# Decoder layer: feed-forward values turned by a transfer, attention's output product from rounded parts, attention's norm a tile ahead

**Trace summary.** How to read it: one execution, slowest core, us unless ns; L and a number is a source line. 1 busy time by engine, 2 the same in 40 slices (tenths; PEclk the granted TensorE clock), 3 DMA queues, 4 the chain that set the end, 5 groups by cost and what they waited for, 6 DMA issues and landing times.

```text
span 1281.8 us, 33139 instructions
## 1 busy us (share of the span) xinstructions
PE 1206.6 (94%) x11283; PEld 1010.7 (79%) x11315; DVE 996.5 (78%) x2476; ACT 702.8 (55%) x1588; POOL 830.9 (65%) x1466
## 2 busy tenths in 40 slices
PE   3789999999999999999999999999999999999864
PEld 3678888888888888888888888888888888888743
DVE  3676788888778888877888887788888778878555
ACT  3565556655555665555566555556555555655432
POOL 3576666667666666766666676666667666666541
PEclk7799999999999999999999999999999999999986
DMA  8300000000000000000000000000000000000000
GB/s 275 113 13 14 14 10 19 16 12 16 16 12 8 16 16 12 16 16 11 9 16 16 12 16 16 10 10 16 16 12 16 16 9 12 12 14 14 6 5 9
DMA packets 30646, 28.64 MB, mean 22 GB/s; under 512 B 7696, under 2 KB 28944, under 8 KB 30352
## 3 DMA queue, kind: packets, MB, share of 16 engines
q1 hardware_dynamic: 27680, 28.11, 6.9%
q10 hardware_dynamic: 2928, 0.03, 0.1%
HBM read 23.93 MB, written 4.19 MB: 22 GB/s over the span
## 4 chain that ended last, share of the span: by engine, by line
PE 87%; DVE 4%; POOL 3%; issue 3%; ACT 2%; DMA 1%; POOLq 0%; DVEq 0%; ACTq 0%; SPq 0%
PE bank L1325 18%; PE bank L1415 17%; PE bank L1244 5%; PE bank L1407 5%; PE bank L1385 5%; PE bank L1298 4%; PE bank L1253 4%; PE bank L1216 2%; PE bank L1440 2%; PE bank L1338 2%; PE bank L1435 2%; PE bank L1453 2%; PE bank L1233 2%; PE bank L1395 2%; PE bank L1217 2%
## 5 line engine op out<-in xcount | busy, mean ns | idle before, releaser
L1325 PE MATMUL bank<-xcT,wq 128*128 128x128 f32 x2048 | 236.2, 276 | 1.6 <-ACT xcT L658 1.6
L1325 PEld LDWEIGHTS bank<-xcT,wq 128*128 128x128 f32 x2048 | 231.1, 192 | 6.2 <-issue 2.0
L1415 PE MATMUL bank<-wo,oT 128*128 128x256 f32 x1024 | 231.4, 379 | 0.0
L1415 PEld LDWEIGHTS bank<-wo,oT 128*128 128x128 f32 x1024 | 190.0, 190 | 23.4
L887 DVE SCALAR_TENSOR_TENSOR xc<-bank,cw,xc 128x124 f32<-128x124 f32 (+2 forms) x576 | 163.7, 339 | 15.1 <-ACT xc L628 8.4
L673 ACT ACTIVATE qT<-bank,bqT 128x128 f32<-128x128 f32 x384 | 109.4, 368 | 47.4 <-PE bank L1325 47.0
L1039 DVE SCALAR_TENSOR_TENSOR h<-h,bank 128x512 f32<-128x512 f32 x64 | 44.0, 687 | 81.7 <-ACT h L712 81.7
L429 POOL TENSOR_TENSOR rq<-rq,minus_half 128x16 f32<-128x16 f32 x32 | 93.1, 2909 | 7.8 <-DVE rq L983 7.8
L441 POOL TENSOR_TENSOR pr<-pr,mask 128x512 f32<-128x512 f32 x64 | 82.9, 1316 | 14.0 <-DVE pr L990 14.0
L451 POOL TENSOR_TENSOR pr<-pr,mx 128x512 f32<-128x512 f32 x64 | 65.4, 1043 | 40.1 <-DVE mx L1002 40.1
L996 DVE TENSOR_REDUCE mx<-pr 128x8 f32<-128x512 f32 x64 | 43.9, 686 | 55.7 <-POOL pr L441 55.7
(11 more groups left out here) (224 smaller groups left out, 3075.7 us busy)
## 6 DMA issues: line engine op xcount, KB each, us to landing
x_in<-in_x SPq DMA_DIRECT2D x32, 128.0 KB, 2.0
c_in<-in_ctx SPq DMA_DIRECT2D x32, 128.0 KB, 2.0
x_m<-in_x SPq DMA_DIRECT2D x32, 128.0 KB, 2.0
out<-x SPq DMA_DIRECT2D x32, 128.0 KB, 1.7
wq<-in_L_xattn_Wq SPq DMA_DIRECT2D x1, 2048.0 KB, 14.2
wo<-in_L_xattn_Wo SPq DMA_DIRECT2D x1, 2048.0 KB, 12.4
w_in<-in_L_attn_W_in SPq DMA_DIRECT2D x1, 1024.0 KB, 6.3
qT<-in_L_ffn_w_gate SPq DMA_DIRECT2D x1, 1024.0 KB, 10.7
```

The lines of the kernel that those rows point to most:

```text
L1325: last = mm(x_Qbank[g][:, (n % 4) * P:(n % 4 + 1) * P], wq[:, c, n * HD:(n + 1) * HD], xcT[:, c, :], start=(c == 0), stop=(c == DC - 1))
L1415: last = mm(X1[:, 0:D], oT[:, n, :, :], wo[:, n, :], start=(n == 0), stop=(n == NH - 1))
```

**Timings so far.**

| | before |
|---|---|
| median of 3 runs | 1284.77 us |
| the profiled execution's own time | 1283.53 us |
| its span | 1281.8 us |
| mean granted TensorE clock | 0.979 |
| TensorE busy | 1206.6 us (94%) |
| VectorE busy | 996.5 us (78%) |
| GpSimd busy | 830.9 us (65%) |
| ScalarE busy | 702.8 us (55%) |
| chain that ended last, on TensorE | 87% |

**Task.**

```python
x = x + _L0_attn_ref(_layernorm(x), ...)              # state-space block (called m_ in the kernel)
x = x + _L0_xattn_ref(_layernorm(x), ctx, mask, ...)  # cross attention (x_)
x = x + _L0_ffn_ref(_layernorm(x), ...)               # feed-forward (f_)
# cross attention
q = rmsnorm((h @ Wq + bq), qn_w)   # 16 heads of 128
k = rmsnorm((e @ Wk + bk), kn_w); v = e @ Wv + bv     # 4 heads of 128, repeated 4 times
probs = softmax(q @ k.T / sqrt(128) + mask)
return (probs @ v).reshape(b, s, 2048) @ Wo
# feed-forward, bit_linear = product of an 8-bit rounded input and a ternary weight
h = silu(bit_linear(x, w_gate)) * bit_linear(x, w_up)
return bit_linear(rms_norm(h, ln_weight), w_down)     # 1024 -> 256
```

**Patch.**

- `oT` and `wo` are replaced by pairs of float32r tiles: `o_hi`, `o_lo`, `wo_hi`, `wo_lo`. ScalarE writes the rounded parts from PSUM, and the differences are taken by VectorE (two quarters, from PSUM) and by GpSimd (two quarters, from copies that ScalarE makes in `o_f`). The output product is a `split_product` for each head. `Wo` is loaded in two halves and split at the start.
- The eight TensorE transposes of `h_qb` and ScalarE's copy are replaced by one `dma_start_transpose` on the SyncE queue, from SBUF to SBUF.
- Attention's layer norm of a tile is made at the end of the body before; a copy `x_k` holds the values for the residual.
- The sums of squares of the keys are accumulated by ScalarE's Square (four instructions of 128 columns) in place of one of 512 and VectorE's reduce.
- `m_gate` is cut into `m_skip` and `m_gate`, and the order of the steps changes in the bodies of VectorE, ScalarE and GpSimd. TensorE keeps its order, without the transposes.
- Some buffers share memory: `h_sq` with `pr`, `o_f` with `ksq` and `th`, the staged weights with `hh` and `stage`.

```diff
+            def turn_h(t):                       # SyncE, at the end of its body
+                after(sp, s["f_hq2"], t + 1)
...
+                after(sp, s["f_out"], t)
...
+                sp.dma_start_transpose(h_qT, h_qb).then_inc(s["f_hT"].sem, 16)
...
+            def x_o_low(t, n):                   # GpSimd
+                after(pool, x_of[n], t + 1)
+                heads = slice(8 * n, 8 * n + 8)
+                g.tensor_tensor(o_lo[:, heads, n, :], o_f[n], o_hi[:, heads, n, :].bitcast(F32),
+                                ALU.subtract).then_inc(x_ol[n][n].sem, 1)
...
+            def x_hold(t):                       # ScalarE
+                after(act, s["m_x1"], t + 1)
+                after(act, s["x_copy"], t)
+                sc.copy(x_k[:], x1[:]).then_inc(s["x_hold"].sem, 1)
...
-                sc.activation(ksq[:], kb[:], ACT.Square).then_inc(s["x_ksq"].sem, 1)
+                for n in range(NKV):
+                    last = sc.activation(ksq[:, n, :], kb[:, n, :], ACT.Square, accum_out=kss[:, 0, n:n + 1])
+                last.then_inc(s["x_ksq"].sem, 1)
...
-                sc.copy(oT[:, 8 * n:8 * n + 8, a, :],
-                        x_Obank[n][a][:, :].rearrange("p (h l) -> p h l", h=8)).then_inc(x_oT[n][a].sem, 1)
+                sc.copy(o_hi[:, 8 * n:8 * n + 8, a, :],
+                        x_Obank[n][a][:, :].rearrange("p (h l) -> p h l", h=8)).then_inc(x_oh[n][a].sem, 1)
+
+            def x_o_copy(t, n):
+                sc.copy(o_f[n], x_Obank[n][n][:, :].rearrange("p (h l) -> p h l", h=8)).then_inc(x_of[n].sem, 1)
...
-            def f_hT_copy(t):
-                after(act, s["f_HT"], t + 1)
-                sc.copy(h_qT[:], F1[:, :].bitcast(BF16).rearrange("p (c n) -> p c n", c=FC)).then_inc(s["f_hT"].sem, 1)
...
-            def x_k_sum(t):                      # VectorE
-                after(dve, s["x_ksq"], t + 1)
-                v.tensor_reduce(kss[:, 0, :], ksq[:], AX.X, ALU.add).then_inc(s["x_kss"].sem, 1)
+            def x_o_low(t, n, a):
+                after(dve, x_oh[n][a], t + 1)
+                heads = slice(8 * n, 8 * n + 8)
+                v.tensor_tensor(o_lo[:, heads, a, :], x_Obank[n][a][:, :].rearrange("p (h l) -> p h l", h=8),
+                                o_hi[:, heads, a, :].bitcast(F32), ALU.subtract).then_inc(x_ol[n][a].sem, 1)
...
             def x_output(t, half):
                 if half == 0:
-                    after(pe, x_oT[1][1], t + 1)
+                    after(pe, x_ol[1][1], t + 1)
+                    after(pe, x_ol[0][1], t + 1)
                 for n in range(half * NH // 2, (half + 1) * NH // 2):
-                    last = mm(X1[:, 0:D], oT[:, n, :, :], wo[:, n, :], start=(n == 0), stop=(n == NH - 1))
+                    last = split_product(X1[:, 0:D], (o_hi[:, n, :, :], o_lo[:, n, :, :]), (wo_hi[:, n, :], wo_lo[:, n, :]),
+                                         n == 0, n == NH - 1)
...
-            def f_h_turn(t):
-                after(pe, s["f_hq2"], t + 1)
-                for j in range(FC):
-                    last = nc.tensor.transpose(F1[:, j * 64:(j + 1) * 64].bitcast(BF16), h_qb[:, j * P:(j + 1) * P], identb[:])
-                last.then_inc(s["f_HT"].sem, 1)
-
             def f_down(t):
-                after(pe, s["f_hT"], t + 1)
+                count(pe, s["f_hT"], t * 16 + 16)
```

More of the change, by code:

```diff
@@ L99, in decoder_layer @@
         w_out = sb("w_out", [P, XCH, D])
-        wo = sb("wo", [P, NH, D])
+        wo_hi = sb("wo_hi", [P, NH, D], F32R)
+        wo_lo = sb("wo_lo", [P, NH, D], F32R)
         bqT = sb("bqT", [P, NH])
@@ L163, in decoder_layer @@
         pT = sb("pT", [P, NPAIR, P])
-        oT = sb("oT", [P, NH, 2, SEQ])
+        with nc.sbuf_tensor("stage", [P, 2, 2 * FF], F32) as stage:
+            pass
+        o_hi = sb("o_hi", [P, NH, 2, SEQ], F32R)
+        o_lo = sb("o_lo", [P, NH, 2, SEQ], F32R)
+        o_f = [ksq[:].rearrange("p a b -> p (a b)").rearrange("p (h l) -> p h l", h=8),
+               th[:, 0:XCH, :].rearrange("p a b -> p (a b)").rearrange("p (h l) -> p h l", h=8)]
+        wo_stage = stage[:, 1, :].rearrange("p (h n) -> p h n", h=NH // 2)
         wk = pT[:].rearrange("p j n -> p (j n)").rearrange("p (c n) -> p c n", c=DC)
@@ L177, in decoder_layer @@
         f_c = sb("f_c", [P, 3])
[L178 to L182, removed]
+        hh = sb("hh", [P, 2 * FF])
+        h, hl = hh[:, 0:FF], hh[:, FF:2 * FF]
+        h_sq = pr[:].rearrange("p j a e -> p (j a e)")
+        wv = h_sq.rearrange("p (c n) -> p c n", c=DC)
         round_c = sb("round_c", [P, 1])
-        w_stage = [qT[:].rearrange("p a h s -> p (a h s)"), oT[:].rearrange("p h a s -> p (h a s)"), w_dn[:]]
+        w_stage = [qT[:].rearrange("p a h s -> p (a h s)"), stage[:, 0, :], hh[:]]
         w_abs = q2[:].rearrange("p a h s -> p (a h s)")
-        w_tern = [hl[:].bitcast(BF16), h[:].bitcast(BF16), hl[:].bitcast(BF16)]
-        h_qb = sb("h_qb", [P, FF], BF16)
-        h_qT = sb("h_qT", [P, FC, P], BF16)
+        h_q = sb("h_q", [P, 2 * FF], BF16)
+        w_tern = [h_q[:]] * 3
+        h_qb = h_q[:, 0:FF]
+        h_qT = h_q[:, FF:2 * FF].rearrange("p (c n) -> p c n", c=FC)
         bank = [ctx.enter_context(nc.psum_tensor(f"bank{n}", [P, 512], F32)) for n in range(8)]
@@ L207, in decoder_layer @@
           x_sum0+x_inv0+x_sum1+x_inv1 x_p0+x_p1 x_PT0+x_PT1 x_pT0+x_pT1 x_O0+x_O1
-          x_oT00+x_oT01+x_oT10+x_oT11 x_out x_x2
+          x_oh00+x_of00+x_oh11+x_oh10+x_of11+x_oh01 x_ol00+x_ol11 x_ol10+x_ol01 x_out x_x2
           f_copy f_stats+f_mean f_veps+f_rstd f_xn f_am+f_am2+f_r+f_s f_q1+f_q2 f_T f_qTc
           f_G0+f_U0+f_G1+f_U1 f_t0+f_t1 f_g0+f_h0+f_g1+f_h1 f_ss f_hl f_amh f_cs
-          f_su+f_c+f_cc+f_css+f_var+f_rr+f_crr f_max+f_inv+f_dq+f_qs f_hq1+f_hq2 f_HT f_hT f_out f_x3""".split()
+          f_su+f_c+f_cc+f_css+f_var+f_rr+f_crr f_max+f_inv+f_dq+f_qs f_hq1+f_hq2 f_hT f_out f_x3""".split()
         s = {}
@@ L225, in decoder_layer @@
         x_O = [s["x_O0"], s["x_O1"]]
-        x_oT = [[s["x_oT00"], s["x_oT01"]], [s["x_oT10"], s["x_oT11"]]]
+        x_oh = [[s["x_oh00"], s["x_oh01"]], [s["x_oh10"], s["x_oh11"]]]
+        x_of = [s["x_of00"], s["x_of11"]]
+        x_ol = [[s["x_ol00"], s["x_ol01"]], [s["x_ol10"], s["x_ol11"]]]
         x_PTbank = [X1, F1]
@@ L278, in store @@
                 sp.dma_start(out_t[t], x3[:]).then_inc(s["out_stored"].sem, 16)
+            def turn_h(t):
+                after(sp, s["f_hq2"], t + 1)
+                sp.sem_inc(s["sp_waited"].sem, 1)
+                after(sp, s["f_out"], t)
+                sp.sem_inc(s["sp_waited"].sem, 1)
+                count(sp, s["f_hT"], t * 16)
+                sp.sem_inc(s["sp_waited"].sem, 1)
+                sp.dma_start_transpose(h_qT, h_qb).then_inc(s["f_hT"].sem, 16)
             def body(i):
@@ L288, in body @@
                     store(i - 4)
+                if not isinstance(i, int) or 2 < i < TILES + 3:
+                    turn_h(i - 3)
             load_x(1)
@@ L309, in _ @@
             sp.dma_start(bv_r[:], row(bv, NKV * HD)).then_inc(s["w_attn"].sem, 16)
-            sp.dma_start(wo[:], Wo.rearrange("(h p) n -> p h n", p=P)).then_inc(s["w_attn"].sem, 16)
-            for i in range(1, 5):
+            wo_rows = Wo.rearrange("(h p) n -> p h n", p=P)
+            sp.dma_start(wo_stage, wo_rows[:, 0:NH // 2, :]).then_inc(s["w_o_l"].sem, 16)
+            body(1)
+            sp.wait_ge(s["p_olo"].sem, 1)
+            sp.dma_start(wo_stage, wo_rows[:, NH // 2:, :]).then_inc(s["w_o_l"].sem, 16)
+            for i in range(2, 5):
                 body(i)
@@ L418, in x_khat @@
             def x_khat(t):
-                ready(s["x_kss"], t + 1)
+                ready(s["x_ksq"], t + 1)
                 g.tensor_scalar(kss[:, 1, :], kss[:, 0, :], 1.0 / HD, RMS_EPS, ALU.mult, ALU.add).then_inc(s["x_kv"].sem, 1)
@@ L452, in x_prob, with w_o_low @@
                                 ALU.mult).then_inc(x_p[n].sem, 1)
+            def x_o_low(t, n):
[3 more added lines that the diff above has]
+                                ALU.subtract).then_inc(x_ol[n][n].sem, 1)
+            def w_o_low(n):
+                pool.wait_ge(s["p_ohi"].sem, n + 1)
+                heads = slice(8 * n, 8 * n + 8)
+                g.tensor_tensor(wo_lo[:, heads, :], wo_stage, wo_hi[:, heads, :].bitcast(F32),
+                                ALU.subtract).then_inc(s["p_olo"].sem, 1)
             def f_norm(t):
@@ L489, in body @@
                     x_mask(xb, 1)
+                if f is not None:
+                    f_norm(f)
+                if xb is not None:
                     x_sub(xb, 0)
                     x_sub(xb, 1)
[L492 to L495, removed]
+                if m is not None:
+                    m_decay_in(m)
                 if xb is not None:
@@ L511, in body @@
                     m_skip(m)
+                if first == 1:
+                    w_o_low(0)
+                if first == 2:
+                    w_o_low(1)
```

(145 more changed lines are left out.)

72 lines of the change are left out of this document (29 added, 43 removed).

**Estimate beforehand.** TensorE, busy 37.07 of each 37.41 us period, was taken to bound the kernel. Transposes 0.55 plus output product 0.9 gave 1.45 us a period, about 46 us, less some 5 us returned: 1243 us, range 1208 to 1283 us.

**After the run.** Change in run time: -2.2%.

The changed kernel takes 1255.88 us (median of 4 runs, 1254.59 to 1257.26) against 1284.67 us before: a ratio of 0.9775, with a 95% interval of 0.9762 to 0.9787, or 28.8 us less.

What follows compares the result with a forecast made beforehand.

Steps and rivals of the forecast that it cites:

- What leaves TensorE shortens each period: In the loop, work taken from TensorE shortens each of some 32 periods: 1.45 us a period, about 46 us in all.
- The price of the float32r products: Output product: 48 float32r products of 256 columns at 0.125 us, so 6.0 us instead of 6.92 a period.
- The transposes: Feed-forward values in the loop: eight TensorE transposes leave, taking 0.55 us off each period.
- As long as nothing new makes it wait: Condition on the loop's gain of 1.45 us a period: TensorE gets no new waits.
- the other engines have room: In the loop, VectorE, next to bound, stays near 31.5 us of a period near 36.
- May return some 5 us: Longer chains into the output product and the split weights at the start may give back some 5 us.
- The strongest way to the other side: Transfer before the down product has some 5.5 us; at 8.5, TensorE stands 3 us a period, near 1335 us; slower: 0.16.

**Why the prediction was right, and where its size was off.**

The prediction was 1243 us, with 1208 to 1283 as its range: faster it is, but 28.8 us and not 41. The main cause of the outcome is that TensorE, which bounded the loop (37.07 of the 37.41 us of each period, from one tile to the next), has less to do in each period: 1.24 us less for the output product in float32r parts (with the edges to its neighbours) and 0.60 us less without the eight transposes. With both put back, and all else as changed, the kernel took 1276.68 us, so these two carry 20.8 of the 28.8 us; the rest of the change (attention's norm a tile ahead, the keys' sums of squares on ScalarE, the new orders) carries the other 8.1. That rest had no term in the prediction, and its 8.1 us came by luck: what was forecast to bring 41 us, less its costs at both ends, brought 20.8.

- **"What leaves TensorE shortens each period."** Right in kind. TensorE was busy for 37.07 of 37.41 us, and the period fell to 36.01.
- **The price of the float32r products.** The prediction estimated 0.125 us for one of 256 columns from the 512-column ones, and so 6.0 us for 48. They start 0.12 us apart, and the two stretches take 5.93 us, against 7.01 measured in the same way: 1.08 us less. The two neighbouring stretches also lost 0.08 us each, so the term was 1.24 us and not 0.9.
- **The transposes.** 0.55 us was predicted and 0.60 measured.
- **The orders.** The new order of steps, with the norm a tile ahead and the keys' sums on ScalarE, had no term. Together they are worth 8.1 us (1276.68 against 1284.78 in the same session). By the traces it is one step: ScalarE copies the turned feed-forward inputs ahead of two squares, and TensorE no longer idles ahead of the first gate product, 0.27 us a period. The wait stood in the trace of before, 9.5 us over 27 tiles, with no releaser named; the prediction read past it.
- **"As long as nothing new makes it wait" and "the other engines have room."** This is the step that failed. The three gains make 1.24 + 0.60 + 0.27 = 2.1 us a period, and only 1.40 arrived. The other 0.7 us are new waits: 0.41 in the scores, for attention's residual, 0.22 in the sums of squares, for ScalarE's square of the state-space output, and some 0.1 at the turn of the probabilities. Busy shares said there was room (VectorE 30.15, GpSimd 28.58, ScalarE 22.24 of 36.01 us); the chains from one engine to the next had none. With the product put back, 1.24 us of TensorE work cost 0.51 us of period; with the transposes put back, 0.60 cost 0.42. VectorE was forecast at 31.5 us and has 30.15; the engine that gained work is GpSimd, from 25.62 to 28.58 us, and the forecast added nothing for it. With the wait for the residual taken away, by moving a 0.8 us step of GpSimd forward, the period was 35.98 us: the same time then stood at the turn of the probabilities, which begins its second half 0.06 us after GpSimd has scaled them. So the wait for the residual alone does not set the 36.0 us; which step would have to go earlier for the period to fall was not isolated.
- **"May return some 5 us" at the ends.** They returned 12.1. The start, up to the third tile's query products, takes 8.35 us longer, and 7.0 of it goes when the product, and with it the splitting of `Wo`, is put back (122.97 us instead of 129.96). Each half of `Wo` costs a GpSimd difference of 4.5 us over SBUF, during which VectorE's product of two SBUF operands stood for 4.8 us instead of 0.7, and TensorE behind it for 5.3 and 3.0 us. With each difference cut in four, the kernel took 1257.43 us and TensorE waited 6.4 us for what GpSimd makes next; with the second one moved behind the context's rounding, it took 1256.67 us and TensorE waited 4.5 us for what VectorE makes next. Neither is better than 1255.88. So it isn't the one instruction that was seen to stand; that it is the 9 us of added GpSimd work, together with what stands for it on VectorE, fits both runs, but no run parts the two. The end, from the 31st tile's query products on, is 3.75 us longer. Putting the transposes back shortened it by 2.4 us, as there nothing hides the transfer. TensorE's clock was also granted less there, 0.84 on average instead of 0.88, and the end is the part that varies: with the product put back it took 120.56 us in one execution, 4.1 us more than with the changed kernel.
- **The strongest way to the other side** was a transfer longer than the 5.5 us that TensorE left it. It lands 2.7 us after its issue (2.7 to 3.8 over 32), the first product starts some 3.0 us after the values are ready, and inside the loop TensorE does not wait for it. TensorE's four waits for it, 15.0 us, all come after the 31st tile's queries begin, where the kernel before waited 6.7 us for the same values and 3.3 for their copy.

The row that carries the transfer's cost at the end is in the chain of waits of the changed kernel, in its last 9 us (start us, us, what), where the values are finished and turned, and then multiplied:

```profile
1244.79 0.71 DVE h_q L1144
1245.71 2.72 DMA h_q<-h_q
1248.48 1.90 PE bank L1541 x8
```

The kernel before had these in the same place:

```profile
1274.19 0.70 DVE h_qb L1065
1274.94 1.05 PE bank L1446 x8
1276.01 1.02 ACT h_qT L722
1277.08 1.90 PE bank L1453 x8
```

From the end of VectorE's instruction to the first product it is 2.98 us now and was 2.19 us.

**What to carry to other kernels.**

Where one engine is busy for 99% of a loop, work taken from it pays in full only until the next chain is reached. Here 1.4 of 2.1 us came through, and a busy share of 84% on the next engine gave no sign of it; look instead at how late each of its inputs comes. Undo parts of a change together as well as one by one: put back alone, the two parts cost 8.2 and 9.5 us, put back together 20.8. In the 28 periods of the loop they cost 15.3 and 12.6 us alone and 32.8 together, as each alone is in part hidden by the waits that the other one's gain had uncovered; the product's 8.2 us is also what is left after its 7.0 us at the start. Here the transfer that took a turn off the bounding engine cost that engine no wait in the steady loop, and had its price where the pipeline drains; the one-time work at the start, on two engines that stand for one another, cost 7.0 us, a quarter of what the change gained.

**What the runs showed of the hardware.**

- A float32r product of 256 columns starts every 0.12 us at the full clock, the bfloat16 one every 0.109, and the full float32 one took 0.216 us for each of two records. Three of the first beat two of the last, at about five sixths of the time (0.36 against 0.43 us; 5.93 against 7.01 us for sixteen heads).
- VectorE and GpSimd stand for each other over SBUF. A product of two SBUF operands took 4.77 us instead of 0.68 while a GpSimd difference of 2048 columns ran, a scalar operation of 2048 columns took 5.45 instead of 1.23, and with GpSimd's work cut into quarters, the GpSimd side grew from 4.5 to 5.88 and 7.36 us. In the loop GpSimd's scaling of the keys took 1.94 us instead of 1.04: in the new order a VectorE product of two SBUF operands (1.22 us) begins 0.17 us ahead of it. The Trainium skill's page "SBUF — State Buffer", in the section "SBUF: two separate sides", states that one port pair is shared by the two as an exclusive lock held for a whole instruction, that a VectorE operation takes it in a two-port mode or with two SBUF inputs, and that whoever comes second is blocked. The stretched product of two SBUF operands agrees: it began 0.28 us after GpSimd's instruction and ended 0.55 us after it.
- The lost start cost more than the waits. In the changed kernel TensorE idled for 3.03 us up to 103.41 us, and the granted clock fell to 0.50, which is 1.2 GHz, so that the keys' products started 0.43 us apart instead of 0.23. The windows of the changed kernel (columns: stretch, its length, then busy us of TensorE's products, its weight loads, VectorE, ScalarE and GpSimd, granted clock, DMA share, GB/s):

```profile
92.00:100.00 8.00, 7.55 (x60) 6.02 (x59) 7.24 (x16) 6.36 (x18) 6.45 (x6) 1.00 0.00 0
100.00:104.00 4.00, 0.97 (x25) 0.62 (x25) 4.00 (x2) 3.00 (x6) 3.72 (x3) 0.88 0.00 0
104.00:108.00 4.00, 3.17 (x29) 2.18 (x21) 3.97 (x6) 0.00 (x0) 3.92 (x3) 0.50 0.02 4
108.00:112.00 4.00, 3.41 (x35) 2.02 (x35) 2.65 (x4) 2.55 (x10) 2.06 (x3) 0.77 0.11 30
```

  It had been 0.50 from 66 to 72 us too, behind the wait of 5.30 us that ended at 66.25. In the kernel before, the granted clock is 1.00 from 60 to 122 us. With the product put back, the stretch from 92 to 116 us has 1.00 throughout; it was at 0.50 once, around 77 to 83 us. The Trainium skill's page "TensorE: Matmul & The Clock Gate", in the section "What's actually happening", gives the two levels as 1.2 GHz for a cold array and 2.4 GHz for a warm one; the trace agrees in that the products start 0.43 us apart at a granted clock of 0.50 and 0.23 us apart at 1.00.
